# Four orders changed in the steady slot of a fused attention and feed-forward block: qk product before keys-by-values, Z before step, gating before mixing

## The chip, the cores and the metric

The kernel runs on one core of a Trainium2 chip. The metric is the device time of one execution in microseconds. TensorE (PE) does the matmuls, VectorE (DVE) and ScalarE (ACT) do elementwise work and read PSUM, GpSimd (POOL) does elementwise work on SBUF only, SyncE (SP) issues most DMAs. PEld is TensorE's loading of weights.

## The reference

The input is x of 16 sequences of 256 tokens of 128 features, in float32. With a layer norm in front, an attention block and a feed-forward block both read the same normalized tokens, and both results are added to x:

```python
xn = _layernorm(x, axis=-1)
x = x + _L0_attn_ref(xn, ...) + _L0_ffn_ref(xn, ...)

# _L0_attn_ref
x = _ln(x, ln1_w, ln1_b)
qk = _silu(x @ Wqk.T + bqk)
v = _silu(x @ Wv.T + bv)
heads = qk[..., None, :] * gamma + beta          # four heads of 32, then rotary
quad_att = einsum('bgid,bgjd->bgij', qq, qkk) / G + bias   # groups of G = 64 tokens
quad_out = einsum('bgij,bgje->bgie', relu(quad_att) ** 2, vg)
lin_kv = einsum('bgnd,bgne->bde', lk, vg) / n
lin_out = einsum('bgnd,bde->bgne', lq, lin_kv)
gate = _silu(x @ Wg.T + bg)
out = (gate * (qo + lo)) @ Wo.T + bo
return _ln(out, ln2_w, ln2_b)

# _L0_ffn_ref: x_prev is x one token earlier
xr = mu_r * x + (1.0 - mu_r) * x_prev
xk = mu_k * x + (1.0 - mu_k) * x_prev
r = sigmoid(xr @ W_r.T)
out = r * (square(relu(xk @ W_k.T)) @ W_v.T)
```

## The kernel before

The 4,096 tokens are worked in 8 units of 512, two sequences each, numbered 0 to 7. Every engine runs its own list of instructions, written out by hand in one function per engine, and waits on semaphores for the others. There is no planner: the order of the calls in the loop `for u in range(units)` of each engine is the order of its instructions. The loop is a software pipeline. In turn u, which I call slot u, TensorE finishes unit u and prepares unit u+1, and POOL and DVE already normalize unit u+2. I count slots here from one qk product for the next unit to the next (L905, at 23.79, 40.13, 54.82, 68.83, 83.17, 97.50 and 111.84 us of the profile for slots 0 to 6).

TensorE's turn u is: scores (L959), transposes of the linear keys (L966), transposes of unit u+1 (L901), keys of the feed-forward block (L974, reads xk), receptance (L984, reads xr), keys by values (L994), qk product of unit u+1 (L905, L906, L908), quadratic part (L1002, reads a2), linear part (L1011, reads kvs as weights), the heads of unit u+1 (L933, reads Z), the gate products of unit u+1 (L905 to L908 twice), values of the feed-forward block (L1021), output projection (L1032, reads gated), and the value products of unit u+1 (L943 to L945).

What passes between the engines around the change:

- The qk product is made into s by a silu on ACT (L702), s is multiplied by the rotary table into Z on POOL (L333), and Z is what the head product L933 reads.
- Keys by values go into one PSUM bank. ACT copies their high part into kvs (L788), DVE writes their low part into kvs (L520), and the linear product L1011 waits for both sequences' parts. L933 overwrites the same bank.
- On POOL, step (L326) is the difference between neighbouring tokens of unit u+1, made from xnT, which DVE writes (L493). DVE mixes step and xnT into xk (L501) and xr (L506). xk and xr are read in TensorE's turn u+1.
- On POOL, rstd (L296) is the normalization factor of unit u+2, and shift (L303), q_half (L312) and q (L319) are small instructions made from it. ACT normalizes unit u+2 into xa (L688) with shift. DVE transposes q into qT (L480), SP stores qT and loads it back as Q, and DVE rescales xnT with Q in the next turn.
- POOL squares kr into kact (L360) for L1021, makes the low part of lqs (L344), the sum rest (L367), and rstd3 (L374), the last from variances that DVE takes from the output projection (L545 to L552).
- Gating on DVE (L531) multiplies the attention output in PSUM by the gate and writes gated, which L1032 reads. ffn on DVE (L539) waits for L1021.
- ACT's turn has, after the sigmoid (L781): high part of kvs, silu of qk, xa, output bias into PSUM (L799), the copies of the heads (kl L716, qb, lqs), the gate (L735), the value biases into PSUM (L744, read by L943). The output bias needs the centred bias bo.
- In turn 0 alone, DVE centres the output weights and bias (wf, wo_sum, bo_sum, wo L601, bo L603) after the low part of kvs and the rescaling.

The program is written so that waits ahead of an instruction block all that stand behind it on its engine.

Of the kernel before, what the change touches and what calls it, by code (L numbers as in the profile page):

```python
# [45 lines left out]
def block_kernel(nc, x, weights, vectors, rows, consts, out):  # L46
# [8 lines left out]
    with ExitStack() as ctx:  # L55
# [221 lines left out]
        def _(pool):  # L277
# [44 lines left out]
            def steps(n):  # L322
                pool.wait_ge(xnT_ready, n + 1)
                if n:
                    pool.wait_ge(mix_ready, 2 * n)
                pool.tensor_tensor(step[:], xnT[:, :, 1:SEQ + 1], xnT[:, :, 0:SEQ],  # L326
                                   ALU.subtract).then_inc(step_ready, 1)

            def rotary_inputs(n):
                pool.wait_ge(s_ready, n + 1)  # L330
                if n:
                    pool.wait_ge(heads_done, n)
                pool.tensor_tensor(Z[0:2 * QK, :, :], s[:].rearrange("p (b n) -> p b n", b=NB),  # L333
                                   rope[0:2 * QK, :].unsqueeze(1).to_broadcast([2 * QK, NB, SEQ]),
                                   ALU.mult).then_inc(Z_ready, 1)
# [57 lines left out]
            for u in range(units):  # L393
                if u:
                    rstd3s(u - 1)
                    residuals(u)
                if u + 2 < units:
                    rstds(u + 2)
                if u + 1 < units:
                    steps(u + 1)  # L400
                if u + 2 < units:
                    shifts(u + 2)
                    half_ratios(u + 2)
                if u + 1 < units:
                    rotary_inputs(u + 1)
                if u + 2 < units:
                    ratios(u + 2)
                squares(u)
                if u + 1 < units:
                    low_queries(u + 1, kact_ready, u + 1)  # L410
                    rests(u)
# [14 lines left out]
        def _(dve):  # L426
# [199 lines left out]
            for u in range(units):  # L626
                if u == 0:
                    linear_keys(0)
                    stats(2)
                    variances(2)  # L630
                    low_part(1)
                    low_kv(0)
                    rescale(1)
                    centre_output()
                else:
                    if u + 2 < units:
                        stats(u + 2)
                        variances(u + 2)
                    out_norm(u - 1)
                    linear_keys(u)  # L640
                    if u + 1 < units:
                        low_part(u + 1)
                        rescale(u + 1)
                    output(u - 1)
                    low_kv(u)
                if u + 1 < units:
                    mix(u + 1)
                    if u + 2 < units:
                        flip_ratios(u + 2)
                    gate(u)  # L650
                    feed_forward(u)

            u = final
# [29 lines left out]
        def _(act):  # L683
# [99 lines left out]
            def high_kv(u):  # L783
                act.wait_ge(kv_done, u + 1)
                if u:
                    act.wait_ge(att_done, EC * u)
                for b in range(NB):
                    act.activation(kvs[0:2 * QK, b, :], p_kv[2 * b * QK:2 * (b + 1) * QK, 0:E],  # L788
                                   ACT.Identity, scale=1.0 / SEQ).then_inc(kvh_ready, 1)
# [38 lines left out]
            for u in range(units):  # L828
                silu_values(u)
                if u == 0:  # L830
                    copy_queries(0)
                scores_relu(u)
                if u + 1 < units:
                    high_part(u + 1)
                scores_square(u)
                keys_relu(u)
                sigmoid(u)
                high_kv(u)
                if u + 1 < units:
                    silu_qk(u + 1)  # L840
                if u + 2 < units:
                    normalize(u + 2)
                output_bias(u, [p_o] if u < final else p_last)
                if u + 1 < units:
                    move_heads(u + 1)
                    silu_gate(u + 1)
                    value_biases(u + 1)
# [14 lines left out]
        def _(pe):  # L862
# [185 lines left out]
            for u in range(units):  # L1048
                scores(u)
                linear_keys(u)  # L1050
                if u + 1 < units:
                    transposes(u + 1)
                mix_keys(u)
                receptance(u)
                keys_by_values(u)
                if u + 1 < units:
                    project_qk(u + 1)
                quadratic(u)
                linear(u)
                if u + 1 < units:  # L1060
                    rotary_heads(u + 1)
                    project_gate(u + 1)
                mix_values(u)
                project_output(u, [p_o] if u < final else p_last)
                if u + 1 < units:
                    project_values(u + 1)
# [57 lines left out]
```

## Time and profile before

| what | us |
|---|---|
| median of 3 runs | 138.61 |
| lowest, highest | 138.19, 139.77 |
| profiled execution | 138.18 |
| its span | 136.2 |
| PE busy | 123.7 (91%) |
| PEld busy | 97.4 (71%) |
| DVE busy | 105.3 (77%) |
| ACT busy | 93.8 (69%) |
| POOL busy | 88.3 (65%) |

The page has the granted clock of TensorE and the busy tenths of the engines in 40 slices:

```profile
PE   6979859958999899999999999999999999999950
...
DVE  0776994899889996979797779957894679869562
ACT  1456943489488958887887778796879684877340
POOL 4566634376498349866896769865995666457062
PEclk9999986999999999999999999999999999999998
```

The span is the time from the first to the last instruction; the device time of the same execution is 1.98 us more. A digit is the busy share of a slice of 3.4 us in tenths. A matmul's duration in a row includes its way through the array, so the time that one takes from the next is the difference of two starts. "[0.28 <-POOL Z L333]" behind a row says how long the engine sat idle before it and what ended that.

### The profile page before, as it was taken

What the parts mean: (1) busy time and instruction counts of PE and PEld (TensorE: products, weight loads), DVE (VectorE), ACT (ScalarE), POOL (GpSimd) and SP (SyncE); (2) the same over time, 40 slices, a digit from 0 to 9 for tenths busy, and PEclk for the clock granted to TensorE, in tenths of its full rate; (3) what the DMA queues carried; (4) which work ended last, traced back from release to release, by engine and by line L of the source; (5) the groups of instructions that cost most, each with busy time, mean ns of one, the idle gap of its engine ahead of it and who ended that gap; (6) DMA issues with size and microseconds to landing.
All of it is one profiled execution on the core that took longest, in us unless ns stands there. A gap on an engine that the chain in (4) does not pass through costs nothing.

```text
span 136.2 us, 3007 instructions
## 1 busy us (share of the span) xinstructions
PE 123.7 (91%) x963; PEld 97.4 (71%) x963; DVE 105.3 (77%) x305; ACT 93.8 (69%) x190; POOL 88.3 (65%) x102
## 2 busy tenths in 40 slices
PE   6979859958999899999999999999999999999950
PEld 2445726838968797879786977698779968896940
DVE  0776994899889996979797779957894679869562
ACT  1456943489488958887887778796879684877340
POOL 4566634376498349866896769865995666457062
PEclk9999986999999999999999999999999999999998
DMA  4935102001502131204120412030022102000202
GB/s 137 257 85 197 54 20 79 5 0 39 153 8 79 32 101 60 82 20 127 49 77 1 159 38 72 13 98 17 0 77 60 63 0 77 24 19 0 84 0 77
DMA packets 12545, 8.65 MB, mean 63 GB/s; under 512 B 2193, under 2 KB 10898, under 8 KB 12530
## 3 DMA queue, kind: packets, MB, share of 16 engines
q1 hardware_dynamic: 10672, 6.80, 16.7%
q10 hardware_dynamic: 1858, 1.66, 4.8%
q8 instruction: 8, 0.13, 0.4%
q14 instruction: 7, 0.06, 0.1%
HBM read 5.36 MB, written 2.11 MB: 55 GB/s over the span
## 4 chain that ended last, share of the span: by engine, by line
PE 45%; issue 17%; POOL 17%; DVE 15%; ACT 2%; POOLq 1%; DVEq 0%; ACTq 0%
PE ps L1032 7%; PE ps L1002 4%; PE ps L870 4%; PE ps L933 4%; POOL Z L333 4%; PE ps L974 3%; PE ps L984 3%; PE ps L994 3%; DVE xa L461 3%; POOL rest L367 3%; POOL xb L353 3%; POOL lqs L344 3%; DVE xk L501 3%; DVE gated L531 2%; PE ps L959 2%
## 5 line engine op out<-in xcount | busy, mean ns | idle before, releaser
L344 POOL TENSOR_TENSOR lqs<-qb,lqs 32x512 fp32r<-32x512 f32 x8 | 10.1, 1267 | 11.6 <-issue 7.8
L1032 PE MATMUL ps<-wo,gated 128*128 128x128 f32 x128 | 15.9, 277 | 0.9 <-DVE gated L531 0.8
L1002 PEld LDWEIGHTS ps<-a,v 128*128 128x128 f32 x128 | 15.4, 192 | 1.0 <-issue 0.4
L1032 PEld LDWEIGHTS ps<-wo,gated 128*128 128x128 f32 x128 | 14.9, 192 | 1.5 <-issue 1.4
L1002 PE MATMUL ps<-a,v 128*128 128x128 f32 x128 | 15.7, 276 | 0.0
L296 POOL TENSOR_TENSOR rstd<-var,mhalf 128x8 f32<-128x8 f32 x7 | 11.6, 1657 | 4.4 <-DVE var L446 4.4
L374 POOL TENSOR_TENSOR rstd<-var,mhalf 128x4 f32<-128x4 f32 x7 | 7.1, 1020 | 10.9 <-DVE var L552 10.9
L753 ACT ACTIVATE v<-ps 128x512 f32<-128x512 f32 x16 | 9.4, 595 | 6.7 <-PE ps L945 6.0
L905 PE MATMUL ps<-xhi,whi 128*128 128x512 f32 x24 | 13.1, 545 | 0.7 <-issue 0.7
L558 DVE SCALAR_TENSOR_TENSOR Y<-o,rstd,rest 128x128 f32<-128x128 f32 x32 | 13.4, 477 | 0.4 <-POOL rstd L422 0.3
L984 PEld LDWEIGHTS ps<-w,xr 128*128 128x128 f32 x64 | 9.3, 209 | 4.4 <-issue 4.4
L326 POOL TENSOR_TENSOR step<-xnT 128x512 f32<-128x512 f32 x8 | 8.6, 1078 | 5.5 <-DVE xnT L493 3.9
L333 POOL TENSOR_TENSOR Z<-s,cst 64x512 f32<-64x512 f32 x7 | 9.8, 1406 | 2.5 <-ACT s L702 2.2
L933 PE MATMUL ps<-Z,heads 128*128 128x512 f32 x16 | 8.8, 630 | 2.8 <-POOL Z L333 2.5
L735 ACT ACTIVATE g<-ps,pbias 128x512 f32<-128x512 f32 x16 | 10.8, 677 | 0.7 <-issue 0.3
L688 ACT ACTIVATE xa<-X,shift,rstd 128x128 f32<-128x128 f32 x24 | 9.8, 482 | 1.8 <-POOL shift L303 1.8
L501 DVE SCALAR_TENSOR_TENSOR xk<-step,vec,xnT 128x512 f32<-128x512 f32 x8 | 10.3, 1289 | 0.2
L353 POOL TENSOR_TENSOR xb<-X,row 128x512 f32<-128x512 f32 x8 | 10.2, 1272 | 0.0
L486 DVE TENSOR_TENSOR xlo<-ps,xhi 128x512 fp32r<-128x512 f32 x8 | 5.5, 690 | 6.0 <-ACT xhi L696 6.0
L539 DVE SCALAR_TENSOR_TENSOR ffn<-rt,ps 128x512 f32<-128x512 f32 x8 | 5.5, 684 | 5.9 <-PE ps L1021 5.9
L506 DVE SCALAR_TENSOR_TENSOR xr<-step,vec,xnT 128x512 f32<-128x512 f32 x8 | 9.8, 1223 | 0.0
L943 PE MATMUL ps<-whi,xhi 128*128 128x256 f32 x32 | 9.7, 303 | 0.0
(109 smaller groups left out, 336.3 us busy)
## 6 DMA issues: line engine op xcount, KB each, us to landing
X<-in_x SPq DMA_DIRECT2D x7, 256.0 KB, 4.2
Q<-ratio_rows SPq DMA_DIRECT2D x7, 256.0 KB, 3.4
out_y<-Y SPq DMA_DIRECT2D x7, 256.0 KB, 2.2
lqs<-lqs ACTq DMA_DIRECT2D x8, 64.0 KB, 2.1
ratio_rows<-qT SPq DMA_DIRECT2D x28, 0.5 KB
kb<-kl ACTq DMA_DIRECT2D x7, 64.0 KB, 2.0
w<-in_weights SPq DMA_DIRECT2D x1, 320.0 KB, 9.6
w<-in_weights SPq DMA_DIRECT2D x1, 288.0 KB, 3.6
```

Source lines behind the costliest of these rows:

```text
L296: pool.tensor_tensor(rstd[n % 2][:], var[n % 2][:], mhalf[:], ALU.pow).then_inc(rstd_ready, 1)
L333: pool.tensor_tensor(Z[0:2 * QK, :, :], s[:].rearrange("p (b n) -> p b n", b=NB), rope[0:2 * QK, :].unsqueeze(1).to_broadcast([2 * QK, NB, ...
L344: pool.tensor_tensor(lqs[QK:2 * QK, :], qb[0:QK, :], lqs[0:QK, :].bitcast(F32), ALU.subtract).then_inc(lq_ready, 1)
L353: pool.tensor_tensor(xb[:], X[u % NX][:], ln2b.unsqueeze(1).to_broadcast([P, NT, D]), ALU.add).then_inc(xb_ready, 1)
L501: dve.scalar_tensor_tensor(out=xk[:], in0=step[:], scalar=vec[:, V_MUK:V_MUK + 1], in1=xnT[:, :, 0:SEQ], op0=ALU.mult, op1=ALU.add).then_i ...
L558: dve.scalar_tensor_tensor(out=Y[u % 2][:, t, :], in0=o1[:, t, :], scalar=rstd3[:, t:t + 1], in1=rest[:, t * D:(t + 1) * D], op0=ALU.mult, ...
L735: act.activation(g[n % 2][:, c, :], p_g[:, c, :], ACT.Silu, bias=pbias[:, c:c + 1]).then_inc(g_ready, 1)
L905: pe.matmul(dst, whi[:, at:at + P], xhi[:], start=True, stop=False)
L933: pe.matmul(p_heads, heads[:], Z[:].rearrange("p b n -> p (b n)"), start=True, stop=True).then_inc(heads_done, 1)
L984: last = pe.matmul(p_r[:, tile(t)], xr[:].rearrange("p b n -> p (b n)")[:, tile(t)], w[:, W_R:W_R + D], start=True, stop=True)
L1002: pe.matmul(p_att[:, c, tile(t)], v[:, t, c * P:(c + 1) * P], a2[:, t, :], start=(t == 0), stop=False, skip_group_check=True)
L1032: last = pe.matmul(bank[:, tile(t)], gated[:, c, tile(t)], wo[:, c, :], start=False, stop=(c == EC - 1), skip_group_check=True)
```

## The change

In each of four engines' turns, calls change their places. Nothing else changes: the instructions, their operands and their waits are the same.

```diff
@@ POOL, turn u
                 if u + 2 < units:
                     rstds(u + 2)
-                if u + 1 < units:
-                    steps(u + 1)
-                if u + 2 < units:
                     shifts(u + 2)
                     half_ratios(u + 2)
                 if u + 1 < units:
                     rotary_inputs(u + 1)
+                    steps(u + 1)
                 if u + 2 < units:
                     ratios(u + 2)
@@ DVE, turn u
                 if u + 1 < units:
-                    mix(u + 1)
+                    gate(u)
                     if u + 2 < units:
                         flip_ratios(u + 2)
-                    gate(u)
+                    mix(u + 1)
                     feed_forward(u)
@@ ACT, turn u
                 sigmoid(u)
-                high_kv(u)
                 if u + 1 < units:
                     silu_qk(u + 1)
+                high_kv(u)
                 if u + 2 < units:
                     normalize(u + 2)
@@ TensorE, turn u
                 receptance(u)
-                keys_by_values(u)
                 if u + 1 < units:
                     project_qk(u + 1)
+                keys_by_values(u)
                 quadratic(u)
```

On TensorE the piece from receptance to the heads (L984 to L933) stood so before:

```order
L984 MATMUL ps<-w,xr 128x128 x4
L994 MATMUL ps<-v,lk 32x256 x8
L905 MATMUL ps<-xhi,whi 128x512
L906 MATMUL ps<-xhi,wlo 128x512
L908 MATMUL ps<-xlo,whi 128x512
L1002 MATMUL ps<-a,v 128x128 x8
L1011 MATMUL ps<-lqs,kvs 128x256 x4
L933 MATMUL ps<-Z,heads 128x512
```

and stands so now, with line numbers lower by two:

```order
L982 MATMUL ps<-w,xr 128x128 x4
L903 MATMUL ps<-xhi,whi 128x512
L904 MATMUL ps<-xhi,wlo 128x512
L906 MATMUL ps<-xlo,whi 128x512
L992 MATMUL ps<-v,lk 32x256 x8
L1000 MATMUL ps<-a,v 128x128 x8
L1009 MATMUL ps<-lqs,kvs 128x256 x4
L931 MATMUL ps<-Z,heads 128x512
```

The three qk matmuls have passed the eight of keys by values; on ACT the silu into s has passed the two copies into kvs in the same way.

On POOL the piece from the normalization factor (rstd) to the squares (kact) stood so before:

```order
L296 TENSOR_TENSOR rstd<-var,mhalf 128x8
L326 TENSOR_TENSOR step<-xnT 128x512
L303 TENSOR_TENSOR shift<-minus,rstd 128x4
L312 TENSOR_TENSOR q_half<-rstd,var 128x4
L333 TENSOR_TENSOR Z<-s,cst 64x512
L319 TENSOR_TENSOR q<-q_half,rstd 128x4
L360 TENSOR_TENSOR kact<-kr 128x512
```

and stands so now:

```order
L296 TENSOR_TENSOR rstd<-var,mhalf 128x8
L303 TENSOR_TENSOR shift<-minus,rstd 128x4
L312 TENSOR_TENSOR q_half<-rstd,var 128x4
L333 TENSOR_TENSOR Z<-s,cst 64x512
L326 TENSOR_TENSOR step<-xnT 128x512
L319 TENSOR_TENSOR q<-q_half,rstd 128x4
L360 TENSOR_TENSOR kact<-kr 128x512
```

Step has moved behind shift, q_half and Z, and stays ahead of q and kact.

On DVE the piece from the low part of kvs to ffn stood so before:

```order
L520 SCALAR_TENSOR_TENSOR kvs<-ps,kvs 32x256 x2
L501 SCALAR_TENSOR_TENSOR xk<-step,vec,xnT 128x512
L506 SCALAR_TENSOR_TENSOR xr<-step,vec,xnT 128x512
L480 STREAM_TRANSPOSE qT<-q 128x32
L531 TENSOR_TENSOR gated<-ps,g 128x512 x2
L539 SCALAR_TENSOR_TENSOR ffn<-rt,ps 128x512
```

and stands so now:

```order
L518 SCALAR_TENSOR_TENSOR kvs<-ps,kvs 32x256 x2
L529 TENSOR_TENSOR gated<-ps,g 128x512 x2
L478 STREAM_TRANSPOSE qT<-q 128x32
L499 SCALAR_TENSOR_TENSOR xk<-step,vec,xnT 128x512
L504 SCALAR_TENSOR_TENSOR xr<-step,vec,xnT 128x512
L537 SCALAR_TENSOR_TENSOR ffn<-rt,ps 128x512
```

Gating and mixing have changed places around qT.

## Rows read from the trace of the kernel before

**Rows 1.** Busy time by slot; columns: stretch, length, busy us of each engine, clock, DMA.

```profile
40.13:54.82 14.69, 14.26 (x121) 11.67 (x117) 13.16 (x38) 11.47 (x23) 10.33 (x12) 1.00 0.22 63
54.82:68.83 14.01, 14.01 (x121) 11.58 (x118) 11.94 (x38) 11.46 (x23) 10.76 (x11) 1.00 0.24 67
68.83:83.17 14.34, 14.06 (x121) 11.58 (x118) 11.50 (x38) 11.46 (x23) 10.94 (x12) 1.00 0.21 66
...
97.50:111.84 14.34, 14.06 (x122) 11.59 (x118) 10.14 (x25) 11.46 (x23) 10.34 (x12) 1.00 0.16 48
```

**Rows 2.** Timeline, TensorE matmuls of slot 3; columns: start, us, engine, line, operation, idle before.

```profile
67.83 1.07 PE L994 MATMUL ps<-v,lk 128*32 128x256 f32 x16
68.83 0.50 PE L905 MATMUL ps<-xhi,whi 128*128 128x512 f32 x1
...
69.63 1.95 PE L1002 MATMUL ps<-a,v 128*128 128x128 f32 x16
71.33 0.72 PE L1011 MATMUL ps<-lqs,kvs 96*128 96x256 f32 x4
72.33 1.10 PE L933 MATMUL ps<-Z,heads 128*128 128x512 f32 x2 [0.28 <-POOL Z L333]
...
74.66 1.05 PE L1021 MATMUL ps<-wf,kact 128*128 128x128 f32 x8
75.55 1.95 PE L1032 MATMUL ps<-wo,gated 128*128 128x128 f32 x16
```

**Rows 3.** Timeline, POOL in slot 3.

```profile
69.16 1.04 POOL L326 TENSOR_TENSOR step<-xnT 128x512 f32<-128x512 f32 x1
...
70.59 1.59 POOL L333 TENSOR_TENSOR Z<-s,cst 64x512 f32<-64x512 f32 x1
```

**Rows 4.** Timeline, DVE and ACT in slot 3.

```profile
66.81 0.69 DVE L486 TENSOR_TENSOR xlo<-ps,xhi 128x512 fp32r<-128x512 f32 x1 [0.79 <-ACT xhi L696]
...
68.97 0.78 ACT L788 ACTIVATE kvs<-ps 64x256 fp32r<-64x256 f32 x2 [0.34 <-PE ps L994]
...
69.38 0.87 DVE L520 SCALAR_TENSOR_TENSOR kvs<-ps,kvs 32x256 fp32r<-32x256 f32 x2 [0.23 <-ACT kvs L788]
...
69.83 0.68 ACT L702 ACTIVATE s<-ps,pbias 64x512 f32<-64x512 f32 x1
...
70.28 0.77 DVE L501 SCALAR_TENSOR_TENSOR xk<-step,vec,xnT 128x512 f32<-128x512 f32 x1
...
70.97 1.76 DVE L506 SCALAR_TENSOR_TENSOR xr<-step,vec,xnT 128x512 f32<-128x512 f32 x1
...
73.46 0.59 ACT L716 ACTIVATE kl<-ps 64x512 f32<-64x512 f32 x1 [0.92 <-PE ps L933]
```

**Rows 5.** Timeline, TensorE and DVE near the gating of slot 1.

```profile
45.63 1.06 PE L1021 MATMUL ps<-wf,kact 128*128 128x128 f32 x8
...
45.68 1.29 DVE L531 TENSOR_TENSOR gated<-ps,g 128x512 f32<-128x512 f32 x2
...
47.12 2.02 PE L1032 MATMUL ps<-wo,gated 128*128 128x128 f32 x16 [0.43 <-DVE gated L531]
```

**Rows 6.** Timeline, all engines in slot 0.

```profile
24.34 0.87 DVE L520 SCALAR_TENSOR_TENSOR kvs<-ps,kvs 32x256 fp32r<-32x256 f32 x2 [2.24 <-ACT kvs L788]
...
27.31 1.26 POOL L333 TENSOR_TENSOR Z<-s,cst 64x512 f32<-64x512 f32 x1
...
28.95 0.60 ACT L799 ACTIVATE ps<-bo 128x512 f32<-128x512 f32 x1
...
29.85 0.59 ACT L716 ACTIVATE kl<-ps 64x512 f32<-64x512 f32 x1 [0.30 <-PE ps L933]
...
32.80 1.11 ACT L744 ACTIVATE ps<-row 128x512 f32<-128x512 f32 x2
...
34.23 0.36 PE L943 MATMUL ps<-whi,xhi 128*128 128x256 f32 x1
```

**Rows 7.** The wo tile: the instructions that write it; duration ns min/median/max.

```profile
L601 DVE TENSOR_SCALAR wo<-w,wo_sum x2: 286/816/1347, 27.2 to 27.4; 128x128 f32<-128x128 f32 x2
```

## The prediction, made before the changed kernel was run

> **What bounds the kernel now.** I read the busy time by slot first, a slot running from one qk product for the next unit (L905) to the next. TensorE is busy for nearly all of every steady slot at a granted clock of 1.00, and the slots are not equally long: 14.69 us in slot 1, 14.01 in slot 2, 14.34 in slots 3, 4 and 5 alike [rows 1]. The same instructions run in each, so the differences are waits of TensorE and nothing else, and what the change can win is what is left of those waits.
>
> Next the timeline of TensorE in slot 3 [rows 2]. The chain reads L994 (keys by values) 67.83, L905 (qk product) 68.83, L1002 (quadratic) 69.63, L1011 (linear) 71.33, L933 (heads) 72.33, L1021 74.66, L1032 75.55. From start to start: L994 takes 1.00 us, the three qk products 0.80, L1002 1.70, L1021 0.89. L1011 to L933 takes 1.00, and the row names Z on POOL as what ended the idle time. L1011 is four matmuls in 0.72 us of which one lasts 0.28, so the last starts 0.44 after the first, and with one more pitch of about 0.12 L933 could start at 0.56. So 0.44 us of slot 3 is a wait for Z. In slots 4 and 5, as long as slot 3, it is the same. Slot 2 is 0.33 shorter, so 0.44 - 0.33 = 0.11 us is left there.
>
> On POOL, step starts at 69.16, without idle time behind rstd, and Z at 70.59, after step's 1.04 us and two small instructions [rows 3]. POOL sat idle before neither, so Z waits for POOL's own order here, and its 1.59 us end at 72.18, with L933 0.15 behind. Step is needed by nobody but the mixing for the next unit.
>
> In slot 1 the gating shows the other wait [rows 5]: L1021 starts at 45.63 and L1032 only at 47.12, 1.49 us later, where slot 3 needs 0.89; the row names gated, which DVE started at 45.68, behind xk and xr in its order. That is a wait of 0.60 us.
>
> **The change part by part.** *POOL: Z ahead of step.* It removes about 1.0 us from what stands between rstd and Z. Of the 1.43 us from 69.16 to 70.59 some 0.4 are left, so Z can start at 69.60 if s is there. *TensorE: qk ahead of keys-by-values.* The qk product starts 1.00 us earlier (67.83), its s on ACT 1.00 us earlier too (69.83 becomes 68.83, as silu now stands ahead of the kvs copy on ACT), so s is there at 69.5 [rows 4]. Z then ends at 69.60 + 1.26 = 70.9 (1.26 is Z in slot 0 [rows 6]), L933 can start at 71.33 + 0.56 = 71.89, and Z no longer holds it: 1.0 us of margin. In slot 2, and in slots 1 and 6, which I take to be like it, Z waits for s instead of POOL, and the same 1.00 us covers the remaining 0.11. Gains: 3 x 0.44 + 3 x 0.11 = 1.65 us.
>
> The price of that order is that kv is done 0.80 us later. The kvs copy on ACT starts 0.14 after L994 ends, the first low part on DVE 0.41 after that, and the two low parts take 0.87 [rows 4]: 1.42 us from the end of L994. L994 will end where L1002 starts (69.63), so kvs is complete at 71.05, and L1011 needs it at 71.33 less about 0.14 for the signal (as from Z's end, 72.18, to L933, 72.33). That leaves a margin of 0.14 us. It costs nothing, but it is the thinnest cover of the change; if it is gone, each slot pays what is missing.
>
> *DVE: gating ahead of mixing.* The gating waits for L1011, which ends 0.56 after 71.33, and comes at about 72.0 to 73.3 by its 1.29 us [rows 5]. What is queued behind it is qT, xk, xr and then ffn. Of these, qT starts SP's round trip of the ratios through memory, with store and load of the next units behind it on SP's queue; it stood behind xr, which ended at 72.73, and moves to 73.3. The result is read only after the next slot's xhi, some 8 us on. xk is wanted by the next slot's keys product, ahead of its L994, at about 80 us. ffn waits for L1021 anyway, which ends at 75.55 now and at 75.1 then, and could start 0.3 later; xk and xr took 0.77 and 1.76 us [rows 4], which from 73.5 would end at 76.0, 0.6 past the 75.4 where ffn could start. But the 1.76 was beside Z, which will be over; xk is 0.77 here with nothing but small POOL work beside it. At twice 0.77 they end at 75.0. If ffn is late by 0.6, the chain from it over the statistics and rstd3 to Z is late by 0.6 against the 1.0 us of margin that Z has got. So nothing is charged in the steady slots, and in slot 1 the wait of 0.60 us goes. (14.69 less 14.01 is 0.68; the last 0.08 of slot 1 I leave where it is.)
>
> *Slot 0* is the hard one. L933 waits there for Z, which POOL starts at 27.31 behind a step that waited for the rescaling on DVE [rows 6]; Z will be ready by 26 and this wait, and the one of L1032 for gating, both go. But they don't both become time. The low part of kvs at 24.34 comes 0.80 later, and the rescaling and the centring of wo and bo stand behind it on DVE. The output bias on ACT (28.95) waits for them, and behind it stand the head copies, from kl at 29.85 on, and the value biases at 32.80. ACT had 0.30 us of idle time before kl, so the biases come 0.50 later; the first of the two (1.11 us together) is ready at about 32.80 + 0.50 + 0.70 = 34.0, and L943, now at 34.23, gains 0.23 at the least. At the most: of the two wo instructions from 27.16 on one took 0.29 and the other 1.35 [rows 7], and it lay across Z, which started at 27.31; with both at 0.3 the output bias would start at 29.75 - 1.0 = 28.75, and L943 about 1.0 to 1.2 before the 34.0 just found, a gain of up to 1.4. DVE's stretch now meets step and kact instead of Z. The end it is nearest to is the lower one, since POOL is no less busy beside it, and I take 0.5. The Trainium skill (SBUF — State Buffer, Who interferes with whom) says that a tensor_scalar in a two-port mode and GpSimd shut each other out for a whole instruction. By that rule the 1.35 us is a wait for Z to end, and the gain is about 0.3 if kact gets in ahead of the second wo and up to 1.4 if it does not; this trace agrees, as Z's 1.26 from 27.31 ends where the second wo's work would begin.
>
> Sum: 1.65 + 0.60 + 0.5 = 2.75 us. The profiled execution took 138.18 us (136.2 of span), so 135.4; the median of the three runs stands 0.43 above it, at 138.61. Between the two readings I predict **135.6 us**.
>
> **The rivals.**
> 1. *The forecast*, 135.0 to 136.2: all waits for Z and the one for gating in slot 1 go, slot 0 gives about 0.5. Chance 0.55.
> 2. *Slot 0 pays in full.* The centring does not meet kact, and 1.4 instead of 0.5 us comes: 134.6. For it: q stands between step and kact and may leave room. Against: kact follows at once. Chance 0.12.
> 3. *kvs takes the place of Z.* The margin of 0.14 us is made of signal times that the trace shows only in another order. If they are each a little longer, L1011 waits 0.2 us in slots 1 to 6: 1.2 back, 136.8. Chance 0.15.
> 4. *ACT becomes the bound.* kvs now starts 0.80 later, at 69.77, and xa behind it at 69.77 + 0.86 = 70.6 instead of the 70.4 behind s. The 0.92 us of idle time before kl [rows 4] shrink by these 0.2 and by the 0.44 that the heads come earlier, to 0.3. If that is 0.6 too optimistic, 0.3 a slot or 6 x 0.3 = 1.8 us come back: 137.4. With smaller mishaps of the mixing in front of ffn, whose price I bound by the 0.6 above in three slots, this end has a chance of 0.13.
> 5. *Slower than before: Z lands on kvs.* Z on POOL now runs at 69.6 to 70.9 and the low parts of kvs on DVE at 70.2 to 71.05. xr beside Z took 1.76 us against 0.77 for xk, the same shape and form [rows 3, 4], 1.0 longer. If kvs is held up as much, it ends at 72.05, L1011 starts 0.86 late in six slots, 5.2 us against the 2.75 won: 141. It decides from 0.45 us of delay a slot on, 0.6 of lengthening. Held up only until Z is over (kvs from 70.9 to 71.8), it is 0.55 a slot, 3.3 us: 138.9. Against it: the kvs pair of slot 3 lies beside step (69.16 to 70.20) and takes 0.87, as in slot 0, long before POOL's Z of 27.31 [rows 6]. Chance 0.05. The page of the Trainium skill named above says that a DVE instruction with at most one input in SBUF does not contend with GpSimd; kvs has one, the other is in PSUM, and the 0.87 beside step agrees.
>
> That the change does not do what it says can be left out for POOL and DVE, whose engines run in program order. It can be true of the qk product only if its own inputs are late; xlo is done at 67.50, before L984 ends at 67.83.
>
> **How the numbers follow.** The likeliest case gives 135.6. With rivals 2 and 3, from 134.2 (0.4 below the estimate for slot 0 in full) to 137.2, the range holds 0.82. About 1%, or 1.4 us, is what a measurement of this kernel can tell from no change, so faster means below 137.2: cases 1 to 3, 0.82. Case 4 is within 1%, 0.13. Case 5 is slower, 0.05.
>
> **What would show it.** Right: slots 2 to 5 all 13.9 us long, L1011 to L933 0.56, no idle time of TensorE put down to Z or to gated after slot 0, xr never at 1.7. The order on ACT shows s ahead of kvs. Wrong: L1011 more than 1.70 after L1002 (kvs late, case 3, or case 5 if kvs takes over 1.0); L943 more than 1.7 after L1032 in steady slots (ACT, case 4); ffn starting more than 0.3 after L1021's end (mixing in its way). In slot 0, the time of the output bias on ACT decides: 28.7 for case 2, 29.4 to 29.8 for the forecast.

## The result and the profile after

The changed kernel took 134.62 us as the median of 4 runs (133.52 to 136.14), the kernel before, with one run more, 139.19 (138.19 to 139.81). The ratio is 0.9652, with a 95% interval of 0.9548 to 0.9756. Some executions of every kernel fall into a slower state, over 1.5% above its fastest, and ratios, as well as the times of the experiments below, leave these out. Compared once more on another occasion, with 6 runs, the ratio was 0.978 (0.9731 to 0.9829). So the change makes the kernel 2 to 4% faster. The two intervals hardly meet. The two traces of the changed kernel agree to 0.01 us in slots 1 to 6 and to 0.03 in slot 0, and say better than the runs where the time went. The profiled execution took 134.53 us with a span of 132.5, against 138.18 and 136.2: 3.7 us less. The prediction was 135.6, with 134.2 to 137.2 for its range.

From the page of the changed kernel, the granted clock by slice:

```profile
PEclk9999985999999999999999999999999999999998
```

The clock is as it was: one stretch at half, in the start of slot 0. Busy time by slot, slots 1 and 3, the columns as in [rows 1] (lines of the changed kernel are lower by two, the qk product is L903):

```profile
38.27:52.09 13.82, 13.82 (x121) 11.37 (x119) 10.27 (x37) 11.48 (x24) 10.30 (x13) 1.00 0.26 68
...
65.90:79.71 13.81, 13.81 (x120) 11.35 (x119) 10.26 (x37) 11.46 (x24) 10.14 (x12) 1.00 0.24 68
```

Before, the slots took 14.69, 14.01, 14.34 and 14.34 us. Now all take 13.81 or 13.82, slot 2 too, and TensorE is busy for the whole of them. The start of the first turn's keys product (L972, before L974) and of each one after it divides the two executions so that slot 0 is whole too:

| from one keys product to the next | before | after | won |
|---|---|---|---|
| span's start to the first | 19.26 | 19.09 | 0.17 |
| slot 0 | 18.03 | 17.51 | 0.52 |
| slot 1 | 14.69 | 13.81 | 0.88 |
| slot 2 | 14.00 | 13.82 | 0.18 |
| slots 3, 4, 5 | 14.35, 14.32, 14.34 | 13.81, 13.82, 13.81 | 1.57 |
| slot 6 | 13.69 | 13.32 | 0.37 |
| tail | 13.52 | 13.51 | 0.01 |

The timeline of slot 3, all engines, at the places of [rows 2 to 4]:

```profile
67.84 1.27 POOL L333 TENSOR_TENSOR Z<-s,cst 64x512 f32<-64x512 f32 x1
...
68.32 0.87 DVE L518 SCALAR_TENSOR_TENSOR kvs<-ps,kvs 32x256 fp32r<-32x256 f32 x2 [0.93 <-ACT kvs L786]
...
69.58 0.72 PE L1009 MATMUL ps<-lqs,kvs 96*128 96x256 f32 x4
...
70.14 1.02 PE L931 MATMUL ps<-Z,heads 128*128 128x512 f32 x2
70.20 1.29 DVE L529 TENSOR_TENSOR gated<-ps,g 128x512 f32<-128x512 f32 x2 [1.01 <-PE ps L1009]
...
70.60 0.79 PE L903 MATMUL ps<-xhi,whi 128*128 128x512 f32 x1
...
72.16 0.75 DVE L504 SCALAR_TENSOR_TENSOR xr<-step,vec,xnT 128x512 f32<-128x512 f32 x1
72.39 1.05 PE L1019 MATMUL ps<-wf,kact 128*128 128x128 f32 x8
...
73.27 1.95 PE L1030 MATMUL ps<-wo,gated 128*128 128x128 f32 x16
```

L1009 to L931 is 0.56 us, as against 1.00 before. Z ends at 69.11, 1.0 before L931. The low part of kvs starts 0.48 after Z and lies beside it, and still takes 0.87. xr takes 0.75 instead of 1.76. Gating starts at 70.20, as soon as its own input from L1009 is there, and L1030 follows L1019 by 0.88.

Slot 0, at the places of [rows 6, 7]:

```profile
26.43 0.22 DVE L589 TENSOR_SCALAR wf<-w 128x128 f32<-128x128 f32 x1
...
27.74 1.04 POOL L360 TENSOR_TENSOR kact<-kr 128x512 f32<-128x512 f32 x1
27.75 1.31 DVE L599 TENSOR_SCALAR wo<-w,wo_sum 128x128 f32<-128x128 f32 x2
...
29.29 0.60 ACT L797 ACTIVATE ps<-bo 128x512 f32<-128x512 f32 x1 [2.45 <-DVE bo L601]
...
32.87 1.11 ACT L742 ACTIVATE ps<-row 128x512 f32<-128x512 f32 x2
...
33.51 0.39 PE L941 MATMUL ps<-whi,xhi 128*128 128x256 f32 x1 [0.89 <-ACT ps L742]
```

wo meets kact in place of Z and takes 1.31; the output bias starts at 29.29, and L941 waits for the value biases until 33.51, 0.72 earlier than before.

### The profile page after: what moved, and what is told of

It reads as the page before. It is cut to its first block, busy times and chain, and to the rows that moved or that the text cites. A ratio compares the mean times of both kernels' runs of the same rounds, so it can differ in the third digit from the quotient of the medians.

```text
span 132.5 us, 3007 instructions
## 1 busy us (share of the span) xinstructions
PE 121.9 (92%) x963; PEld 95.8 (72%) x963; DVE 93.9 (71%) x305; ACT 93.8 (71%) x190; POOL 83.7 (63%) x102
## 3 DMA queue, kind: packets, MB, share of 16 engines
q1 hardware_dynamic: 10672, 6.80, 18.4%
## 4 chain that ended last, share of the span: by engine, by line
PE 81%; DVE 7%; ACT 4%; issue 3%; POOL 1%; POOLq 1%; DVEq 0%; ACTq 0%
PE ps L1000 10%; PE ps L1030 9%; PE ps L972 6%; PE ps L992 6%; PE ps L982 6%; PE ps L931 5%; PE ps L1019 4%; PE ps L868 4%; PE ps L906 4%; PE ps L903 4%; PE ps L904 3%; PE ps L957 3%; PE ps L899 3%; DVE xa L459 3%; PE ps L941 3%
## 5 line engine op out<-in xcount | busy, mean ns | idle before, releaser
L1000 PEld LDWEIGHTS ps<-a,v 128*128 128x128 f32 x128 | 14.9, 191 | 3.3 <-issue 3.3
L1000 PE MATMUL ps<-a,v 128*128 128x128 f32 x128 | 16.4, 281 | 0.0
L1030 PE MATMUL ps<-wo,gated 128*128 128x128 f32 x128 | 15.7, 276 | 0.7 <-DVE gated L529 0.5
L1030 PEld LDWEIGHTS ps<-wo,gated 128*128 128x128 f32 x128 | 14.9, 192 | 1.0 <-issue 1.0
L903 PE MATMUL ps<-xhi,whi 128*128 128x512 f32 x24 | 12.9, 539 | 0.7 <-issue 0.7
L529 DVE TENSOR_TENSOR gated<-ps,g 128x512 f32<-128x512 f32 x14 | 9.0, 686 | 6.1 <-PE ps L1009 6.1
L518 DVE SCALAR_TENSOR_TENSOR kvs<-ps,kvs 32x256 fp32r<-32x256 f32 x16 | 6.7, 419 | 9.0 <-ACT kvs L786 8.7
L556 DVE SCALAR_TENSOR_TENSOR Y<-o,rstd,rest 128x128 f32<-128x128 f32 x32 | 11.0, 403 | 0.4 <-POOL rstd L420 0.3
L333 POOL TENSOR_TENSOR Z<-s,cst 64x512 f32<-64x512 f32 x7 | 8.9, 1268 | 3.1 <-ACT s L700 3.1
L941 PE MATMUL ps<-whi,xhi 128*128 128x256 f32 x32 | 9.6, 301 | 0.9 <-ACT ps L742 0.9
L431 DVE BATCH_NORM_STATS2 st<-X 128x6 f32<-128x128 f32 x32 | 6.9, 278 | 4.2 <-DMA X<-in_x 4.2
L972 PE MATMUL ps<-xk,w 128*128 128x512 f32 x16 | 9.3, 663 | 0.5 <-DVE xk L499 0.5
L906 PE MATMUL ps<-xlo,whi 128*128 128x512 f32 x24 | 9.6, 400 | 0.0
```

Of the source, the lines that this page charges most:

```text
L556: dve.scalar_tensor_tensor(out=Y[u % 2][:, t, :], in0=o1[:, t, :], scalar=rstd3[:, t:t + 1], in1=rest[:, t * D:(t + 1) * D], op0=ALU.mult, ...
L903: pe.matmul(dst, whi[:, at:at + P], xhi[:], start=True, stop=False)
L906: return pe.matmul(dst, whi[:, at:at + P], xlo[:], start=False, stop=True)
L941: pe.matmul(dst, xhi[:, at], whi[:, wv], start=False, stop=False, skip_group_check=True)
L972: pe.matmul(p_k, w[:, W_K:W_K + D], xk[:].rearrange("p b n -> p (b n)"), start=True, stop=True).then_inc(k_done, 1)
L1000: pe.matmul(p_att[:, c, tile(t)], v[:, t, c * P:(c + 1) * P], a2[:, t, :], start=(t == 0), stop=False, skip_group_check=True)
```

## The experiments

Each experiment has one profiled execution, and it is read by a table of slots like the one above. All slots from 1 on ran at a granted clock of 1.00 in every one of them. The starting stretch differs from execution to execution (the first keys product came at 18.4 to 20.9 us, at 20.25 and later where the clock was at half once more, near 10 us), so the total of one profiled execution is not compared with another's. The qk product on TensorE and its silu on ACT are moved together throughout, so what each of the two is worth by itself is not shown.

| kernel | slot 0 | slots 1 to 5 | slot 6 |
|---|---|---|---|
| before | 18.03 | 14.69, 14.00, 14.35, 14.32, 14.34 | 13.69 |
| POOL's order alone | 21.62 | 15.54, 15.55, 15.54, 15.53, 15.56 | 14.90 |
| qk product's order alone | 19.81 | 13.83, 13.93, 14.36, 13.81, 13.90 | 13.98 |
| gating's order alone | 17.49 | 14.01, 14.01, 14.01, 14.02, 14.01 | 13.52 |
| POOL and gating | 18.60 | 14.00, 14.02, 14.00, 14.02, 14.00 | 13.52 |
| POOL and qk | 19.05 | 14.36, 14.36, 14.35, 14.37, 14.36 | 13.72 |
| qk and gating | 20.82 | 13.82, 13.88, 13.91, 13.88, 13.88 | 13.99 |
| all three (the change) | 17.51 | 13.81, 13.82, 13.81, 13.82, 13.81 | 13.32 |

Slot 0 is not as clean. Around its start the clock was at half in every execution, for 3.4 us, and for 6.8 us (17.9 to 24.7) in that of qk and gating. In five executions a second stretch at half clock came later in it, while or soon after TensorE had waited:

| kernel | TensorE's wait in slot 0, us | at half clock |
|---|---|---|
| POOL's order alone | 2.96 for gating | 33.5 to 40.3 |
| centring moved in the kernel before (below) | 2.75 for Z | 28.9 to 32.4 |
| qk and gating | 2.40 for Z | 31.6 to 35.0 |
| qk product's order alone | 2.39 for Z | 29.4 to 32.9 |
| POOL and qk | 1.96 for gating | 31.3 to 34.7 |
| before | 1.71 for Z | no second stretch |

In the others no wait in slot 0 was longer than 1.70 us, and there was no second stretch. It costs time: from L1030 to the next keys product TensorE took 7.71 us with POOL's order alone and 6.46 with POOL and qk, against 4.84 for the same piece (L1032 to L974) before. From the head product to the next keys product it took 9.62 us with the qk product's order alone and 8.57 before. So a long slot 0 is in good part slower matmuls, and not the order by itself.

**One order at a time.** *POOL's alone:*

```diff
@@ POOL
-                if u + 1 < units:
-                    steps(u + 1)
-                if u + 2 < units:
                     shifts(u + 2)
                     half_ratios(u + 2)
                 if u + 1 < units:
                     rotary_inputs(u + 1)
+                    steps(u + 1)
```

> POOL's order alone (Z ahead of step). Theory A, the prediction's: in slots 3 to 5 Z waits for POOL's order, so taking step away from in front of it shortens them from 14.34 us to about 14.0, where s is what Z waits for. Theory B, formed from the changed kernel's trace: s starts at 69.83 in slot 3 before and Z at 70.59, 0.76 us behind it, the same 0.77 as in slot 1, so Z was waiting for s all along, and slots 3 to 5 are longer than slot 2 because Z takes 1.59 us beside xr on DVE instead of 1.27; then slots 3 to 5 stay at 14.3. Both: in slot 0 the head product comes about 1.8 us earlier (27 instead of 28.7), but the time there changes by 0 to 1.0 us, since the output bias and the value biases still wait for the centring on DVE. Total by A 136.4 to 137.3 us, by B 137.2 to 138.2, as a profiled execution against 138.2 before.

It took 145.71 us, one run, beside 137.93 for the kernel before, 5.6% slower; the other three runs were at 148.56 to 150.28, and the profile is of the longest. Both theories missed that. The timeline of slot 3:

```profile
76.81 0.68 ACT L700 ACTIVATE s<-ps,pbias 64x512 f32<-64x512 f32 x1
...
77.57 1.27 POOL L333 TENSOR_TENSOR Z<-s,cst 64x512 f32<-64x512 f32 x1 [1.38 <-ACT s L700]
...
78.31 0.72 PE L1009 MATMUL ps<-lqs,kvs 96*128 96x256 f32 x4
78.80 1.03 POOL L326 TENSOR_TENSOR step<-xnT 128x512 f32<-128x512 f32 x1
...
78.98 1.10 PE L931 MATMUL ps<-Z,heads 128*128 128x512 f32 x2
...
79.87 0.75 DVE L499 SCALAR_TENSOR_TENSOR xk<-step,vec,xnT 128x512 f32<-128x512 f32 x1 [2.64 <-POOL step L326]
...
79.95 1.57 POOL L360 TENSOR_TENSOR kact<-kr 128x512 f32<-128x512 f32 x1
...
80.54 1.53 DVE L504 SCALAR_TENSOR_TENSOR xr<-step,vec,xnT 128x512 f32<-128x512 f32 x1
...
82.22 1.29 DVE L529 TENSOR_TENSOR gated<-ps,g 128x512 f32<-128x512 f32 x2
```
```profile
83.66 2.02 PE L1030 MATMUL ps<-wo,gated 128*128 128x128 f32 x16 [0.86 <-DVE gated L529]
```

As to the question asked, theory B holds: Z starts 0.76 us behind s although step is no longer in front of it, and L1009 to L931 is 0.67, because Z takes 1.27 now that xr doesn't lie beside it. The rest is new. Step is made after Z, xk after step (DVE sat idle for it for up to 2.64 us), xr after xk and beside kact (1.53 and 1.57 us for operations that take 0.75 and 1.03 apart), and gating, fourth in the line, starts at 82.22. L1030 waits for it, 0.86 us of idle time and the gap between: it starts 2.00 after L1019 (81.66), which needs 0.89. L1019 is late too, for kact: it starts 2.68 us after L931, against 2.33 with gating's order alone.

Slot 0 took 21.62 us, 3.6 more than before. In it wf, a scaled copy of 128x128 that the centring begins with, took 3.21 us instead of 0.22, beside POOL's Z, step, q and kact (26.40 to 29.81), and gating stood behind it:

```profile
26.70 3.21 DVE L589 TENSOR_SCALAR wf<-w 128x128 f32<-128x128 f32 x1
...
34.16 3.75 PE L1030 MATMUL ps<-wo,gated 128*128 128x128 f32 x16 [2.96 <-DVE gated L529]
```

The half clock after that wait makes up 2.9 of the 3.6 us (7.71 against 4.84, as above). It does not come every time: the run of 145.71 us had a mean granted clock of 0.988 over its 143.8 us, which leaves room for no more than some 3.5 us at half clock in all, where the profiled one had 0.947. In slots 1 to 5, all at full clock, the loss is 6.0 us, and 1.2 in slot 6, which is most of the 7.8 us of that run. So the order of POOL alone is the largest loss of the study, and the runs with gating in front of mixing, below, do not have it.

*The qk product's alone* (TensorE and ACT):

```diff
@@ TensorE
-                keys_by_values(u)
                 if u + 1 < units:
                     project_qk(u + 1)
+                keys_by_values(u)
@@ ACT
-                high_kv(u)
                 if u + 1 < units:
                     silu_qk(u + 1)
+                high_kv(u)
```

> The qk product ahead of keys-by-values on TensorE and its silu ahead of the kvs copy on ACT, nothing else. Theory A: Z stays behind step on POOL, so nothing is won in slots 3 to 5 (14.34), and 0.1 to 0.2 in slots 1, 2 and 6. Theory B: s is early, but POOL is busy until 70.5 of slot 3, so Z starts 0.1 earlier and lies beside xk instead of xr for half its length: slots 3 to 5 between 14.0 and 14.3. Both: in slot 0 keys by values comes 0.8 us later, the rescaling and step with it, and Z behind step, so the head product comes 0.8 later than in the kernel before (29.5) and the value product L943 about 0.5 to 0.8 later than 34.2. Total by A 138.0 to 139, by B 137.2 to 138.5.

139.05 us (138.54 to 139.51, 4 runs) beside 137.93; the ratio is 1.0108 (1.0023 to 1.0193), so it is slightly slower. Slots 1, 2, 4 and 5 fell to 13.81 to 13.93, better than either theory had it, and slot 3 stayed at 14.36, where gating came late behind an xr of 1.68 us. Slot 0 took 19.81 us, 1.8 more than before, and ate all of it: 0.7 by the longer wait for Z, and 1.05 behind it, where the clock was at half. That A's "nothing in slots 3 to 5" is wrong in two of the three speaks for B: Z starts 0.1 to 0.5 us earlier than before, counted from the keys product, lies beside no xr, takes 1.26 or 1.27, and is over in time. In slot 6, 0.3 us longer than before, the run of qk and gating below has the reason.

*Gating's alone* (DVE):

```diff
@@ DVE
-                    mix(u + 1)
+                    gate(u)
                     if u + 2 < units:
                         flip_ratios(u + 2)
-                    gate(u)
+                    mix(u + 1)
```

> Gating ahead of mixing on DVE alone. Theory A: slot 1 loses its wait of 0.60 us, slots 3 to 5 stay at 14.34 since POOL's order is as before. Theory B: with gating in front, xr no longer lies beside Z, Z takes 1.27 us instead of 1.59, and slots 3 to 5 fall to 14.0 too. In slot 0 gating comes some 2 us earlier, L1032 starts 0.5 earlier and L943 0.3 to 0.8 earlier. Total by A 136.8 to 137.4, by B 135.9 to 136.5.

135.63 us (134.76 to 136.76, 8 runs) beside 137.93; the ratio is 0.9845 (0.9754 to 0.9935). In its slot 3:

```profile
68.43 0.68 ACT L702 ACTIVATE s<-ps,pbias 64x512 f32<-64x512 f32 x1
...
69.19 1.27 POOL L333 TENSOR_TENSOR Z<-s,cst 64x512 f32<-64x512 f32 x1
...
69.93 0.72 PE L1011 MATMUL ps<-lqs,kvs 96*128 96x256 f32 x4
...
70.60 1.10 PE L933 MATMUL ps<-Z,heads 128*128 128x512 f32 x2
```

POOL's order is the old one here, step in front of Z, and s to Z is 0.76 as in slot 3 before (69.83 and 70.59 [rows 3, 4]). Yet Z takes 1.27 and not 1.59, and slots 3 to 5 are 14.01. That is theory B without remainder: the 0.33 us by which slots 3 to 5 were longer than slot 2 were xr's doing, not step's. Gating's order alone takes 0.68 us from slot 1, 0.33 each from 3 to 5, and 0.17 from slot 6, where xk and xr had stood in front of gating too, so that L1032 started 1.00 after L1021 before and starts 0.89 after it now.

**Two orders at a time.** The edits are those above, two of the three each.

> Two of three: POOL's order and DVE's order, without the qk product's. Theory: step behind Z is harmless once gating stands ahead of mixing, so the 0.86 to 0.96 us of wait for gating per slot that POOL's order alone gave goes. Z waits for s as before, so slots 1 to 5 are 14.01 us each, as with gating alone (13.81 with the qk product moved too). In slot 0 the head product is no longer behind step, and the kvs low part is not 0.80 later: the keys product of unit 0 to that of unit 1 takes 16.7 to 17.2 us against 17.51 in the changed kernel and 17.49 with gating alone. Total 134.5 to 135.3. Rival: the gain of the three orders is a sum of three, and this one has 1.01 (POOL) plus 0.985 (gating) or worse: slots well above 14.01.

136.69 us, one run, beside 139.03; a second took 139.09 and is the one profiled. The steady slots came as expected, 14.00 to 14.02, so step behind Z is harmless with gating in front. Slot 0 did not: 18.60 instead of 16.7 to 17.2. Its timeline has the reason:

```profile
27.13 1.27 POOL L333 TENSOR_TENSOR Z<-s,cst 64x512 f32<-64x512 f32 x1 [1.87 <-ACT s L700]
27.42 3.21 DVE L589 TENSOR_SCALAR wf<-w 128x128 f32<-128x128 f32 x1
```

wf took 3.21 us, as with POOL's order alone; it takes 0.22 in the changed kernel. POOL ran Z, step, q and kact from 27.13 to 30.54 without a gap, and wf ended at 30.63. The centring, the output bias (32.16) and gating (32.04) all stood behind it. In the changed kernel wf slipped in ahead of step, since step had waited for xnT.

> POOL's order and the qk product's, mixing still ahead of gating on DVE. Theory: gating waits behind xk and xr, these for step, and step for Z; but with s 1.0 us earlier Z and step are 1.0 earlier than with POOL's order alone. By the changed kernel's trace step ends 4.97 us after the receptance product starts, xk and xr beside kact end some 2.3 later, gating 1.5 after that, at 8.6 to 8.8, and L1030 could start at 8.18: a wait of 0.4 to 0.6 us a slot, slots of 14.2 to 14.5 against 15.54 with POOL's order alone. Total 137 to 141. Rival: without the wait for s nothing holds gating up, and slots are 13.9.

138.38 us, one run (a second took 140.63), beside 139.03, and slots of 14.35 to 14.37, within what was expected and far from 13.9. In slot 3:

```profile
75.66 2.02 PE L1030 MATMUL ps<-wo,gated 128*128 128x128 f32 x16 [0.30 <-DVE gated L529]
```

L1030 waits 0.30 us for a gating that starts only as L1019 does. The early s takes 1.18 us a slot from the 15.54 of POOL's order alone; the last 0.55 down to 13.81 come only with gating in front of mixing.

> The qk product's order and DVE's order, POOL as before. Theory: in the steady slots step in front of Z costs nothing to 0.1 us, since POOL is through with it and the two small ones 3.67 us after the receptance product starts, and Z then ends 4.94 after, against the 5.05 at which TensorE comes to the head product: slots of 13.81 to 13.95. What POOL's order is worth stands in slot 0: there Z waits behind step for the rescaling, 0.8 later than before the change, so the head product comes at about 29.3 and the slot (keys product of unit 0 to that of unit 1) takes 19 to 19.8 us as with the qk product alone, against 17.51. Total 135.9 to 137.0. Rival, the prediction's reading: POOL's order is what shortens slots 3 to 5, and without it they stay at 14.3.

138.57 us (5 runs) beside 139.03; the ratio is 0.9937 (0.9857 to 1.0017). Slot 4:

```profile
84.59 1.04 POOL L326 TENSOR_TENSOR step<-xnT 128x512 f32<-128x512 f32 x1
...
85.51 0.87 DVE L520 SCALAR_TENSOR_TENSOR kvs<-ps,kvs 32x256 fp32r<-32x256 f32 x2 [0.93 <-ACT kvs L788]
...
85.89 1.27 POOL L333 TENSOR_TENSOR Z<-s,cst 64x512 f32<-64x512 f32 x1
...
86.77 0.72 PE L1011 MATMUL ps<-lqs,kvs 96*128 96x256 f32 x4
...
87.33 1.07 PE L933 MATMUL ps<-Z,heads 128*128 128x512 f32 x2
```

Step stands in front of Z, and L1011 to L933 is 0.56 all the same; the slots are 13.82 to 13.91. So POOL's order is worth 0.01 to 0.10 us a slot in slots 1 to 5, 0.06 in the mean, where the other two are made, and the prediction's reading of it is refuted. In slot 6 it is worth 0.67 (13.99 and 13.32):

```profile
111.22 2.93 DVE L558 SCALAR_TENSOR_TENSOR Y<-o,rstd,rest 128x128 f32<-128x128 f32 x4
...
115.19 0.71 PE L1011 MATMUL ps<-lqs,kvs 96*128 96x256 f32 x4 [0.42 <-DVE kvs L520]
```

There step, in front of Z, lies beside the four instructions on DVE that make Y, and so does Z. The four take 2.93 us, against 1.13 in the steady slots of the changed kernel, the low part of kvs comes behind them, and the linear product waits 0.42 us for it. The qk product's order alone has the same 2.93 and 0.41 in slot 6. That is what rival 3 forecast, kvs in the place of Z, though by another way. The larger part of POOL's worth is in slot 0:

```profile
30.24 1.10 PE L933 MATMUL ps<-Z,heads 128*128 128x512 f32 x2 [2.40 <-POOL Z L333]
...
33.39 1.81 PE L1021 MATMUL ps<-wf,kact 128*128 128x128 f32 x8
```

There the head product waits 2.40 us for a Z that stands behind step, and step waits for the rescaling. Slot 0 took 20.82 us, 3.3 more than with all three. Of that, 1.0 lies ahead of the linear product, where the first stretch at half clock was twice as long as in the changed kernel; nothing in the trace ties that to the order. From the linear product to the head product it took 3.12 us against 0.56, by the wait. After it the clock fell to half again: the eight L1021 matmuls take 1.81 us against 1.05.

**Past the change.** In slot 0 of the changed kernel DVE sat idle for 2.98 us ahead of the kvs low part, and the centring stood behind it:

```diff
@@ DVE, turn 0, on top of the change
                     low_part(1)
+                    centre_output()
                     low_kv(0)
                     rescale(1)
-                    centre_output()
```

> The changed kernel, and in slot 0 the centring of the output weights and bias (0.3 to 1.4 us of DVE work) ahead of the low part of kvs, where DVE sat idle for 2.98 us waiting for the kvs copy. Theory: slot 0 is bound by the line kvs low part, rescaling, centring, output bias, head copies, value biases, L941; with the centring done by 24 us the output bias starts by 27 instead of 29.29, the value biases at about 30.8 instead of 32.87, gating by 27 instead of 29.18, and L941 at about 31.6 instead of 33.51: 1.5 to 1.9 us less, 132.6 to 133.0 against 134.5. Rival: the space is filled by another wait (the square kact, which waits for step and the rescaling, or the ratios' round trip before slot 1), and the gain is under 0.5 us.

133.52 us (132.88 to 134.25, 4 runs) beside 137.93, slot 0 at 15.50 us instead of 17.51, and all others as before. It was run once more next to the changed kernel:

> The changed kernel again, on the same chip and beside the kernel of the next run. Slots 1 to 5 are 13.81 us; 134 to 135 us in all.

> The changed kernel with the centring ahead of the low part of kvs in slot 0, to be compared with the changed kernel on the same chip. Slot 0 took 15.50 us against 17.51 in single profiles; so 1.5 to 2.0 us less than the changed kernel. Rival: part of it is given back later or was the start-up of that execution, and the difference is under 1 us.

The changed kernel took 135.27 us (134.35 to 135.65, 6 runs), this one 132.7 (131.75 to 133.09, 4 runs), with ratios of 0.978 (0.9731 to 0.9829) and 0.9603 (0.9535 to 0.9671) to the kernel before; slot 0 was 17.48 and 15.52. So 2.0 us are won in slot 0 and kept, and this version beats both kernels.

```profile
26.52 0.58 ACT L797 ACTIVATE ps<-bo 128x512 f32<-128x512 f32 x1
...
31.38 0.36 PE L941 MATMUL ps<-whi,xhi 128*128 128x256 f32 x1
```

The output bias starts at 26.52 and L941 at 31.38, without idle time put down to anything.

The same move, with POOL's and gating's order only, was to tell whether POOL kept wf out:

> POOL's order and gating's order, as in the run of these two, with the centring in slot 0 moved ahead of the low part of kvs. In the run of the two orders wf, a copy of 128x128 on DVE that takes 0.2 us elsewhere, took 3.21 us while POOL ran Z, step, q and kact without a gap, and slot 0 took 18.6 us. Theory: DVE's wf was kept out for as long as POOL's instructions followed each other; done two microseconds earlier, beside the rstd power on POOL, it takes 0.2 as it did in the changed kernel with the same move, and slot 0 falls to 15.5 to 15.9 us; slots 1 to 5 stay at 14.0. Rival: the 3.21 us has another cause (wf's input or the kvs copy), and slot 0 stays above 17.

132.84 us, one run (a second took 135.02), beside 137.99. wf took 0.22 us, slot 0 15.46, slots 1 to 5 14.00 or 14.01. That is as the theory had it: the same instruction, moved away from POOL's unbroken row, is as short as ever. It then ran at 21.22, beside rstd on POOL (20.78 to 22.44), so not every instruction of POOL keeps it out; which property of the row does was not tried.

And on the kernel before, without any of the change:

> The kernel before with only the centring of slot 0 moved ahead of the low part of kvs. Theory: slot 0 there is held up by Z behind step (1.71 us before the head product) and by gating behind xk and xr, so the move gives less than in the changed kernel, where it gave 2.0 us: xk, xr and gating come about 2 us earlier, the output bias too, but the head product stays at 28.6 and L943 33.5 to 33.7 at the earliest instead of 34.23. Slot 0 17.3 to 17.6 instead of 18.03, slots 3 to 5 at 14.34, total 137.5 to 138. Rival: the centring is the bound of slot 0 in both kernels and 2 us go here too.

140.41 us (139.73 to 141.09, 2 runs) beside 137.99, a ratio of 1.0175 (0.995 to 1.04), which leaves no change open. Its slot 0 took 19.92 us, 1.9 longer than before and not 0.5 shorter; both theories missed. Timeline and windows of slot 0:

```profile
27.33 0.75 DVE L506 SCALAR_TENSOR_TENSOR xr<-step,vec,xnT 128x512 f32<-128x512 f32 x1
27.42 1.77 POOL L333 TENSOR_TENSOR Z<-s,cst 64x512 f32<-64x512 f32 x1
...
29.34 2.04 PE L933 MATMUL ps<-Z,heads 128*128 128x512 f32 x2 [2.75 <-POOL Z L333]
```

```profile
26.00:36.00 10.00, 7.25 (x39) 5.65 (x39) 4.48 (x13) 6.17 (x12) 6.50 (x8) 0.83 0.24 65
```

With the centring out of the way, xr slid beside Z, Z took 1.77, and the head product waited 2.75 us instead of 1.71 and then ran at a granted clock of half (its two take 2.04 us against 1.10 in slot 0 before; 0.83 in the mean of 26 to 36 us, where the kernel before has 1.00). Of the 1.9 us, 1.05 is the wait and 0.87 what follows the head product. An edit that takes 2.0 us from slot 0 after the change lengthened it in the one execution traced ahead of it.

## Why the prediction was right, and where it was not

*The time and its cause in the main.* The kernel came out 2 to 4% faster by losing TensorE's waits for Z and for gating, as forecast. The steady slot was forecast at 13.9 us and is 13.81; L1009 to L931 was forecast at 0.56 and is 0.56; xr was never at 1.7 again; the output bias of slot 0 was forecast at 29.4 to 29.8 and came at 29.29, with slot 0 starting 0.17 earlier; slot 0 gave 0.52 for 0.5.

*The step that failed: "Z waits for POOL's own order here".* In [rows 3, 4] s starts at 69.83 and Z at 70.59. The prediction took the absence of idle time ahead of Z as proof that POOL's order held it, and let Z wait for s in slots 1, 2 and 6 only. But s lasts 0.68, so Z started 0.08 after its input was there. What made slot 3 longer than slot 2 stood in the same two groups: Z 1.59 us beside an xr of 1.76, and Z 1.26 in slot 0 without xr. In slot 2 before, which is 0.33 shorter, step stands in front of Z as well, and xr comes after Z:

```profile
56.58 1.27 POOL L333 TENSOR_TENSOR Z<-s,cst 64x512 f32<-64x512 f32 x1 [0.45 <-ACT s L702]
...
58.33 0.74 DVE L506 SCALAR_TENSOR_TENSOR xr<-step,vec,xnT 128x512 f32<-128x512 f32 x1
```

The prediction even used the 1.26 for Z's new length, and did not ask what the other 0.33 had been. Gating's order alone gives those 0.33 in slots 3 to 5, POOL's order with the other two in place gives 0.06 in the mean. That the forecast for these slots held all the same is luck of the package: the gain was put down to POOL's order, and came from gating's, which was made with it.

*The step that was missing: what the three orders do to each other.* The prediction priced them as three terms and added them. The single runs stand at +1.1% (qk), -1.5% (gating) and +5.6% (POOL), which sum to a loss, where the whole is a gain. "Step is needed by nobody but the mixing" was true, but in the old order mixing stands in front of gating, so step is needed by gating and L1030. For POOL's order made alone this working forecast a gain of 1 to 2 us (theory A of that run); it is a loss of 7.8.

*Terms that were mis-sized.* The sum was 2.75 us, and 3.7 were measured between the profiled executions. A wait for Z costs more than its own length: after it the gap from the first head matmul to the next product is 0.53 us, and 0.46 without it (72.33 to 72.86 before, 70.14 to 70.60 now). The weight load for the head product starts 0.03 us ahead of it before (72.30) and 0.12 ahead now (70.02), so it is not made early where Z itself is late. So 0.52 and not 0.44 in slots 3 to 5, and 0.18 and not 0.11 in slots 1, 2 and 6. That is 6 times 0.08, about 0.5 us. Slot 6 gave 0.37 where 0.11 was counted; beside the 0.08 that is 0.18, and gating's order alone takes 0.17 there, so the wait for gating that the prediction priced in slot 1 only was in slot 6 too. Slot 1 gave the 0.08 too that the prediction had left where it was. The start of the execution is 0.17 us of accident.

*The rivals.* kvs (rival 3): it was complete at 69.19 and L1009 started at 69.58, a margin of 0.39 less the signal, wider than the 0.14 worked out, since L1000 to L1009 takes 1.81 now instead of 1.70. The time between them is 4.49 us from the receptance product to L1009 both before (66.84 to 71.33) and after (65.09 to 69.58), so the swap itself costs TensorE nothing. In slot 6 of the runs without POOL's order kvs did hold L1011 up, by 0.4 us, so the rival was real and the full change avoids it. ACT (rival 4): 0.47 us of idle time was left ahead of kl where 0.3 was forecast. Slower by Z on kvs (rival 5): kvs took 0.87 beside Z in the changed kernel and in slot 4 above, so it is refuted, in agreement with what the Trainium skill says of a DVE instruction with one input in SBUF (SBUF — State Buffer, Who interferes with whom). Rival 2, slot 0 in full: kact got in at 27.74, ahead of the second wo, which was shut out as Z had done; the moved centring of the last experiments shows that 2.0 us lay there and not the 0.9 above the forecast that was priced.

## What to carry to other kernels

An engine with no idle time ahead of an instruction is not shown to be what it waited for: subtract the end of its input from its start in every slot, and where the same instruction has two durations in one trace, find what lies beside the long one before pricing an order. When a change moves the same chain on several engines, follow each moved instruction's readers through the order of every other engine, old and new, and price the parts together: here one part alone cost 5.6% and all three won 2 to 4%. And when a prologue slot is bound by one line of work, look for idle time ahead of it on the same engine: 0.5 us came from the three orders there, 2.0 more from moving the one-off work into it. The same move ahead of the change lengthened the slot, so it has to be priced in the kernel that it goes into.

## What the runs showed of the hardware

Two things were not expected. First, POOL can keep a DVE instruction out for longer than one of its own: in two runs (POOL's order alone, and POOL and gating) wf took 3.21 us beside four POOL instructions in a row and ended 0.1 us after the last of them, and it took 0.21 or 0.22 in every other run, beside rstd too. The Trainium skill (SBUF — State Buffer, Who interferes with whom) has the loser of the shared pair blocked for the whole of the other's instruction; these traces agree that it is blocked, and show it blocked until the end of a row of four. And in the pair of xr and kact both got longer, 0.75 to 1.53 and 1.03 to 1.57, while gating and the low part of kvs, which read one input from PSUM, kept their 1.29 beside kact (slot 6 of the changed kernel) and 0.87 beside Z. Second, waits of TensorE of 1.96 to 2.96 us in slot 0, each in one piece, came with TensorE's clock at 1.2 GHz during or soon after them in all five profiled executions that had one, and waits of 1.54 to 1.71 us, in three others, did not. A wait that looks free may cost its length and then the slower matmuls after it. What decides between the two was not tried, and the run of POOL's order alone with a mean clock of 0.988 says that even there the clock does not fall every time.
